# Every second row of an involution is summed by TensorE alone while a gather runs

## The diff under test

In the rows 61, 63, ..., 83 (`unsummed`, 12 of the 23 rows from `GATHER_AT` on) VectorE no longer adds the three pairs, and TensorE adds all seven products in PSUM where it added four. In the other 11 rows all stays as it was. For those 12 rows TensorE waits for the row's products; the count that it waits for in the other rows leaves them out.

```diff
+        def unsummed(row):
+
+            return row >= GATHER_AT and (row - GATHER_AT) % 2 == 0
+
         def summed(row):
 
+            if unsummed(row):
+                return s["products"], (row + 1) * K7
             mine = by_vector(row)
-            return s["dsum" if mine else "psum"], sum(by_vector(r) == mine for r in range(row + 1))
+            return s["dsum" if mine else "psum"], sum(by_vector(r) == mine and not unsummed(r) for r in range(row + 1))
...
-                    if j == 2 and 0 <= step - 1 < ALL_ROWS and by_vector(step - 1):
+                    if j == 2 and 0 <= step - 1 < ALL_ROWS and by_vector(step - 1) and not unsummed(step - 1):
                         sum_row(step - 1)
...
                     if ky == 0 and c:
                         pe.wait_ge(s["added"], c)
+                    if unsummed(row) and sums[-1] == NA - 1:
+                        sums = (*sums, *range(NA, K7))
                     for j in sums:
                         for i in range(CH // 128):
                             last = nc.tensor.matmul(ps[:, ACC, i * 128:(i + 1) * 128],
                                                     prod[:, row % RING7, j, i * 128:(i + 1) * 128], g["ident"][:, :],
                                                     start=(ky == 0 and j == 0 and i == 0),
-                                                    stop=(ky == K7 - 1 and j == NA - 1 and i == CH // 128 - 1), is_transpose=True)
-                    if sums[-1] == NA - 1:
+                                                    stop=(ky == K7 - 1 and j == sums[-1] >= NA - 1 and i == CH // 128 - 1), is_transpose=True)
+                    if sums[-1] >= NA - 1:
                         last.then_inc(s["row_mm"], 1)
```

## The program it belongs to

```python
x = x + _L0_conv_ref(_gn(x), ...)   # deformable, depthwise
x = x + _L1_conv_ref(_gn(x), ...)   # involution, K = 7
x = x + _L2_conv_ref(_gn(x), ...)   # deformable, bilinear gather
x = x + _L3_conv_ref(_gn(x), ...)   # attention

def _L1_conv_ref(x, w1, b1, gamma, beta, w2, b2):
    ...
    wgt = einsum('oc,bchw->bohw', w2, h) + b2
    wgt = wgt.reshape(B, C, 7, 7, H, W)
    for i in range(7):
        for j in range(7):
            out = out + wgt[:, :, i, j] * xp[:, :, i:i + H, j:j + W]
    return out
```

## Where the time went without the edit

| what | value |
| --- | --- |
| time, median of 3 | 2191.29 us |
| the profiled execution: its time, its span | 2190.36 us, 2188.2 us |
| mean granted TensorE clock | 0.869 |
| busy share of the span, PE, VectorE, ScalarE, GpSimd | 77%, 79%, 55%, 51% |
| sums of a row by VectorE (line 748) | 29, median 1347 ns, from 764.1 to 949.7 us |
| TensorE's adding matmuls (line 954) | 1008, median 273 ns, from 523.5 to 952.2 us |

### One profiled run, no edit

One profiled execution on the slowest core, in us unless ns is written; L12 is line 12 of the kernel. 1 busy time (PEld: TensorE's weight loads), 2 busy tenths in 40 slices (PEclk: granted clock), 3 DMA queues, 4 the chain that ended last, 5 costly groups with the idle time before them and its releaser, 6 DMA issues.

```text
span 2188.2 us, 35551 instructions
## 1 busy us (share of the span) xinstructions
PE 1692.7 (77%) x11884; PEld 901.7 (41%) x11884; DVE 1738.3 (79%) x4078; ACT 1198.5 (55%) x3229; POOL 1107.6 (51%) x1240
## 2 busy tenths in 40 slices
PE   4111111128988989977799999999999999999998
PEld 2111111114554556665355555555434444444433
DVE  4877777777989799963788888888888888888871
ACT  3222222211000157775468888888777777777776
POOL 3777777754656367773777777776130000000000
PEclk8555555557999989999799999999999999999999
DMA  8666666640000146664534344433011111111001
GB/s 262 195 196 194 196 189 197 193 137 1 1 1 1 49 144 185 181 186 151 119 103 108 100 122 110 113 97 82 15 23 24 19 23 28 23 23 28 15 1 44
DMA packets 90661, 212.13 MB, mean 97 GB/s; under 512 B 18416, under 2 KB 43632, under 8 KB 90352
## 3 DMA queue, kind: packets, MB, share of 16 engines
q0 software_dynamic: 51840, 169.91, 26.1%
q1 hardware_dynamic: 38640, 39.97, 8.1%
HBM read 175.21 MB, written 13.37 MB: 86 GB/s over the span
## 4 chain that ended last, share of the span: by engine, by line
PE 43%; ACT 4%; DVE 2%; issue 2%; POOL 1%; DMA 0%; SPq 0%; ACTq 0%; POOLq 0%
PE ps L1751 14%; PE ps L1715 13%; PE ps L1729 11%; ACT l_e L1461 3%; PE ps L1808 2%; DVE l_mx L1585 1%; PE ps L1798 1%; PE ps L1736 1%; ACT corner L1432 1%; PE ps L1762 1%; PE ps L1768 0%; POOL l_part L1329 0%; POOL corner L1319 0%; PE ps L1789 0%; DMA l_qs<-l_part 0%
## 5 line engine op out<-in xcount | busy, mean ns | idle before, releaser
L1585 DVE TENSOR_REDUCE l_mx<-ps 128x1 f32<-128x384 f32 x1728 | 835.6, 548 | 131.0 <-PE ps L1729 130.7
L1461 ACT ACTIVATE l_e<-ps 128x384 f32<-128x384 f32 x1728 | 725.5, 512 | 219.6 <-PE ps L1715 217.9
L1729 PE MATMUL ps<-l_ka,l_qs 96*128 96x384 bf16 x1728 | 572.7, 333 | 15.8 <-DMA l_qs<-l_part 9.6
L1715 PE MATMUL ps<-l_qs,l_ks 99*128 99x384 bf16 x1728 | 566.3, 331 | 9.8 <-ACT l_e L1461 4.0
L451 PE MATMUL ps<-c_ident,l_samp 128*128 128x128 f32 x324 | 78.5, 427 | 364.2 <-DVE l_samp L376 364.2
L739 DVE SCALAR_TENSOR_TENSOR m_prod<-ps,c_b,m_pad 128x384 f32<-128x384 f32 x588 | 324.0, 608 | 40.6 <-PE ps L939 39.4
L1751 PE MATMUL ps<-l_e,l_v_s 128*32 128x384 f32 x3456 | 331.2, 491 | 1.6 <-ACT l_e L1461 0.8
L1715 PEld LDWEIGHTS ps<-l_qs,l_ks 99*128 99x128 bf16 x1728 | 166.3, 97 | 365.0 <-ACT l_e L1461 189.1
L1358 POOL CAST l_nsp<-l_nm 128x3 bf16<-128x3 f32 x96 | 18.4, 191 | 526.9 <-DVE l_nm L1590 495.9
L244 POOL DMA_INDIRECT corner<-table,idx x216 | 226.8, 1050 | 95.1 <-issue 65.5
L367 DVE SCALAR_TENSOR_TENSOR l_samp<-corner,wts,l_samp 128x128 f32<-128x128 f32 x648 | 189.3, 347 | 60.1 <-ACT l_samp L314 54.9
(11 more groups left out here) (198 smaller groups left out, 1884.2 us busy)
## 6 DMA issues: line engine op xcount, KB each, us to landing
corner<-table,idx POOLq DMA_INDIRECT x540, 3.7
l_ka<-l_part SPq DMA_DIRECT2D x96, 72.0 KB
l_ks<-l_part SPq DMA_DIRECT2D x96, 72.0 KB, 2.7
table<-l_tok SPq DMA_DIRECT2D x8, 640.0 KB, 7.3
table<-m_red SPq DMA_DIRECT2D x8, 640.0 KB, 6.3
l_qs<-l_part SPq DMA_DIRECT2D x96, 48.0 KB
l_qs<-l_part SPq DMA_DIRECT2D x96, 24.0 KB
out<-x_map SPq DMA_DIRECT2D x12, 192.0 KB, 1.9
```

The source lines that it names most:

```text
L1461: nc.scalar.activation(e[:, w % 2, i, :], ps[:, st_bank(at), 0:QC], ACT.Exp).then_inc(s["st_free"], 1)
L1585: nc.vector.tensor_reduce(mx[:, ga % MAX_SLOTS, u // NQC, u % NQC:u % NQC + 1], ps[:, ab_bank(at), 0:CH], AX.X, ALU.max) \
L1715: nc.tensor.matmul(ps[:, bank, 0:QC], ks[:, head % 2, kt * 128:(kt + 1) * 128], qs[:, gb % 3, j * QC:(j + 1) * QC], start=True, stop=True) \
L1729: nc.tensor.matmul(ps[:, bank, 0:CH], qs[0:KROWS, ga // CT % 3, q0:q0 + 128], ka[:, head % 2, k0:k0 + CH], start=True, stop=True).then_inc ...
```

## A guess before measuring

TensorE was to become the bound beside the gather: load of 152.6 us against 150 gave a floor of +2.6 us, kept idle time 2.4 more, so 2191.3 + 5.0 = 2196.3 us, range 2190 to 2203.

## On the chip

The kernel needs nearly the same time, 0.36% more.

The changed kernel takes 2196.66 us (median of 24 runs, 2191.61 to 2203.42), the kernel before 2189.23 us in runs on the same chips (24 runs, 2183.35 to 2193.61). The ratio is 1.0036 with a 95% interval of 1.0028 to 1.0044, that is +7.9 us (+6.1 to +9.6). The profiled execution of the changed kernel took 2194.87 us with a span of 2193.0 us; the profiled execution of before had a span of 2188.2 us.

The account below looks back on a forecast made before the run.

Parts of the forecast that it names:

- The bound moves from VectorE to TensorE: Beside the gather, 800 to 950 us: VectorE's load falls to some 131 us, TensorE's rises to 152.6, above the present 150.
- The added matmuls cost 0.116 us each, 12.5 us in all: TensorE beside the gather: 108 more adding matmuls, costed from a run of 24 in 2.78 us, add 12.5 us of load.
- The strongest way to the other side: Beside the gather: added matmuls cost only 0.06 us each, 6.5 us fit TensorE's idle 9.9, about 3 us shorter, 2188 us.
- On top of its load TensorE keeps 2.4 us of idle time: Beside the gather: idle time unrelated to products, 1.3 us, and some remaining product waits add 2.4 us to the +2.6 floor.
- The steps' uneven load: Beside the gather: some product waits stay, as full sums fall in combine-matmul steps, VectorE's heavier steps are the others; within 2.4 us.
- GpSimd's gathers won't hide it: Beside the gather: gathers already wait 5.5 us for TensorE, so a later TensorE delays them and attention starts equally later.

## Afterwards

### Why the prediction was right, and which term was off

The main cause is TensorE's load. Beside the gather TensorE was already busy for 142.6 us of the 153.0 that the 23 rows took, right behind VectorE with 150.3. The change gave it 108 more adding matmuls, at 0.11 us each about 11.9 us, and of its idle time they could fill less than 4 us: from the end of step 60 to the last adding matmul its busy time rose by 10.7 us, its idle time fell by 3.7, and the stretch took 7.0 us longer. What VectorE saved became waiting. The runs show it: with the sums left out of VectorE and nothing added to TensorE the kernel was 6.1 us faster, with the matmuls added and VectorE's sums kept 10.9 us slower, with both, the change itself, 7.9 us slower (ratio 1.0036, 1.0028 to 1.0044).

- *The bound moves from VectorE to TensorE, and VectorE's gain turns into waiting for tap weights.* Right. Between 800 and 950 us VectorE's wait for TensorE went from 2.6 to 22.2 us. With all 23 rows summed by TensorE alone it was 43.3 us in the rows' stretch, and the kernel 16.4 us slower: roughly double the rows, double the cost.
- *The added matmuls cost 0.116 us each, 12.5 us in all.* Nearly right. A run of 33 took 3.77 us where one of 24 took 2.78, so nine cost 0.99 us and the 12 rows 11.9 us; the busy time in the profile rose by 10.7. The figure came from a whole run; the median duration of one such matmul, 273 ns, would have given 29.5 us, since each record lasts longer than the distance to the next.
- *The strongest way to the other side, that an added matmul costs only 0.06 us and fits into TensorE's idle time.* It did not happen: a run of nine more took 0.11 us for each, and with 207 of them added the busy time rose by 21.4 us, 0.10 us each.
- *On top of its load TensorE keeps 2.4 us of idle time, so +5.0 us in all.* This is the term that was off. I took TensorE's idle time, 9.9 us, to shrink to 2.4, since nearly all of its 8.6 us of waiting for products would be slack that the new matmuls fill. That wait fell only to 5.5 us, and the whole idle time of the 23 rows' stretch from 10.4 to 7.6. With VectorE's load lower, a wait of this kind stayed at 5.3 to 6.5 us in total, seven to nine times, in four kernels whose VectorE was idle for 12 to 42 us: this change, the sums left out of VectorE alone, the change made in rows 62, 64, ..., 82, and in all 23 rows. TensorE's whole idle time was 6.7 to 8.0 us in them. So it does not come from VectorE being the fuller engine. The timeline shows where such a wait stands: in steps with three groups of weights, the third is issued right behind the second and has to wait until VectorE has used up the first, since the ring holds two groups. All 30 such waits of these four kernels stand between two groups that follow each other directly, and 17 of them last 0.71 us, however idle VectorE was. A longer ring or another order of the groups was not tried, so that this is the reason is read, not shown.
- *The steps' uneven load adds to the cost.* Not borne out. I had put the remaining waits down to full sums falling beside the combine matmuls. With the change made in the other rows, so that the matmuls fell in the lighter steps, the kernel was still 5.3 us slower (3.1 to 7.7), with 11 rows in place of 12, and TensorE's idle time was 8.0 us against 7.6. The intervals of the two times overlap, so a small share of it isn't excluded.
- *GpSimd's gathers won't hide it, and attention starts later by as much.* Right: GpSimd's wait for TensorE in the 150 us rose from 5.5 to 16.2 us, and from step 60 to the attention layer's first instruction the profiled executions took 238.0 us before and 244.9 after.

The predicted time, 2196.3 us, comes closer to the measured 2196.66 us than the sum deserved, by luck. It built on a time before of 2191.3 us, and more runs of that kernel gave 2189.2, so the forecast difference of 5.0 us stands against a measured one of 7.9 (6.1 to 9.6). The sum was 12.5 us of load less 7.5 us of filled idle time; the profile shows 10.7 and 3.7.

Which figure of TensorE's load is read decides the forecast here. In this stretch the weight loads were busy 105.4 of 153.0 us, the matmuls 142.6. By the first there were 48 us of room and the added matmuls would have fitted; they did not, and the idle gaps between the matmuls, 10.4 us, were the figure that told. The Trainium skill, "Perfetto Trace Analysis", section "Identifying the Most-Contended Engine", advises to judge TensorE's distance to roofline and its headroom by the share of its peak rate that its operations make (MFU) and the busy share of its weight loads, and not by the busy share of its matmuls. For the question asked here, whether more work fits into a stretch, this trace doesn't agree.

### What to carry to other kernels

Before moving work from the fullest engine to the next, compare the receiver's idle time in that stretch with the load it would get: here 10 us against 12, on an engine that kept about 7 us idle in four kernels, however much the other was relieved. Take the cost of one instruction from the difference of two runs of different length (33 against 24), not from the duration of one record. An idle share that stays the same when the engine it waits for is relieved doesn't come from that engine's load; here it looks like the order of the program and the depth of a ring, and it can't be counted as room.

### What the runs showed of the hardware

GpSimd's indirect DMA instructions got shorter when VectorE had fewer sums of two SBUF operands to do beside them. In the rows' stretch the kernel before, with 23 sums, shows (count, busy us, mean ns, idle):

```profile
L565 POOL DMA_INDIRECT corner<-table,idx x107 | 117.7, 1100 | 36.3 <-issue 30.8 <-PE ps L1025 5.5
```

The changed kernel, with 12 sums in its stretch:

```profile
L571 POOL DMA_INDIRECT corner<-table,idx x107 | 109.6, 1025 | 50.6 <-issue 29.3 <-PE ps L1033 21.3
```

With one sum left (all rows by TensorE):

```profile
L571 POOL DMA_INDIRECT corner<-table,idx x105 | 101.1, 963 | 64.6 <-PE ps L1033 36.0 <-issue 28.6
```

The kernel with the matmuls added and all 23 sums kept has a mean of 1090 ns, although its VectorE was idle for 13 us, and with 12 sums the one with the sums left out alone shows 1037 ns and the one with the change in the other rows 1009 ns; so the mean goes with the sums and not with VectorE's idle time. From 1100 to 963 ns over some 106 instructions makes 14.5 us for 22 sums, about 0.7 us for each sum of 1.35 us. None of it reached the end: GpSimd's wait for TensorE took it up. The Trainium skill, "SBUF — State Buffer", section "SBUF: two separate sides", says that a VectorE instruction with two SBUF inputs and a GpSimd instruction that reads SBUF exclude each other at a port pair that they share. These rows agree with it in direction; that the port is the reason was not tried here.
